# The order of two banks in a feed-forward product, and of a transposition and a tile, in a pipelined transformer block

## The chip, the core and the metric

The kernel runs on one core of a Trainium2 chip. A core has TensorE (PE, matrix products; PEld is its loading of weights), VectorE (DVE), ScalarE (ACT), GpSimd (POOL) and SyncE (SP), which here issues the DMAs. Each engine runs its own list of instructions in order, and semaphores tie the lists together. The metric is device time in microseconds (us) of one execution.

## What is computed

Four layers, each added to its input. The change touches only the first, a transformer block on 64 sequences of 64 rows of width 256, with 16 heads of width 16; then come two recurrent layers and a state-space layer, in another part of the program. Cut to what matters:

```python
attn = softmax(q_is @ k_is.T * scale + causal)         # z @ Wq, z @ Wk_is, z @ Wv_is, 16 heads
is_ctx = (attn @ v_is) @ Wo_is + bo_is
cs_ctx = (softmax(q_is @ k_cs.T * scale) @ v_cs) @ Wo_cs + bo_cs    # 4 condition tokens
gate = sigmoid(concat([is_ctx, cs_ctx]) @ Wgate + bgate)
x = ln(z + gate * cs_ctx + (1 - gate) * is_ctx)        # ln1
x = ln(x + gelu(x @ W1 + b1) @ W2 + b2)                # ln2; W1 is 256 x 1024
return x @ Wout + bout
```

## The kernel before

The 64 sequences are 8 chunks of 8; a chunk is four *pairs*, and a pair of sequences is a block of 128 rows. The program runs *slots*, `slot(c, p)` for chunk c and p = 0 to 3, and each engine has its own `slot` function whose order of calls is the order of its instructions. A slot works on four pairs at once: the attention of pair (c, p), the fused projection of the pair one slot back (`projected`), the first half of the feed-forward of the pair two back (`fed`), and the second layer norm and output of the pair three back (`closed`). Chunks 0, 1 and 7 are written out, and so is the drain, three slots without attention behind chunk 7; chunks 2 to 6 are a hardware loop. Behind the drain comes the rest of the kernel.

On TensorE a slot reads: `scores` (L1137 to L1150), `turn_x1` (two transpositions, L1207), `project` (L1198 to L1202), `ff_up` (L1234), `turn_x2` (two transpositions, L1207 again), in some slots a first tile, `transposes` of the probabilities (L1158, L1161), `out_proj` (L1251), the second tile, `pv` (L1176), `ff_down` (L1243). The tiles are those of the next product with `zT`: values of this chunk for p = 0 (`value_tile`, L1118), keys of the next chunk for p = 2 (`key_tile`, L1101), queries of the next chunk for p = 3 (`query_tile`, L1108); p = 1 has none, and chunk 7 has the values alone. The text calls a slot with tiles a tile slot.

The waits that matter here: a tile is written to banks 4 and 5 of PSUM and waits for `abias_done`, which VectorE's `add_bias` (L1425) sets when it has read those banks. `ff_up` fills bank 6 with the first four columns of tiles of the hidden layer and bank 7 with the other four; bank 6 is also where `ff_down` left its sum, which VectorE's `add_ff` (L1447) reads and then sets `y_done`. `turn_x2` waits for `xh2`, set by VectorE's normalisation of `ln2` (L1462, which stands for two such instructions in a slot: that of `ln2` ahead of `add_bias`, that of `ln1` at the end).

VectorE's slot: maxima (L1389), shift, `add_ff`, moments, sums and products of the softmax, normalisation of `ln2`, `add_bias`, later `copy_pT` (L1418), `fuse` (L1432), `residual`, copies of tiles. ScalarE's slot: `copy_x1` (L1584), the exponentials, eight `gelu` (L1602, each 128 x 128, four per bank, with a table load ahead of them), `copy_x2` (L1592, two, out of bank 3 into `x2T`, which `out_proj` needs), `gate` (L1577), the value tile's copies (L1540) or a key tile's (L1532), then the copies of the transposed probabilities (L1553, L1559), which `pv` needs, and `copy_context`.

Of the kernel before, what the change touches and what calls it, by code (L numbers as in the profile page):

```python
# [32 lines left out]
FT = FF // P  # L33
# [7 lines left out]
def cond_resid_kernel(nc, a, out):  # L41

    ctx = ExitStack()
    with ctx:
        def sem(name):
            return ctx.enter_context(nc.semaphore(name))
# [5 lines left out]
        def carve(*dims):  # L52

            n = 1
            for d in dims:
                n *= d
            v = arena[:, taken[0]:taken[0] + n]
            taken[0] += n
            assert taken[0] <= 52800, taken[0]
            names = "abcd"[:len(dims)]  # L60
            if len(dims) == 1:
                return v
            return v.rearrange(f"p ({' '.join(names)}) -> p {' '.join(names)}",
                               **{n: d for n, d in zip(names, dims)})
# [120 lines left out]
        ff_ps = sem("ff_ps")  # L185
# [32 lines left out]
        gelu_done = sem("gelu_done")  # L218
        y_done = sem("y_done")
# [18 lines left out]
        def apart(eng):  # L238


            eng.sem_inc(passed, 1)
# [68 lines left out]
        u = carve(4, CN)  # L310
# [76 lines left out]
        def since(t, begin):  # L387
            return not isinstance(t, int) or t >= begin
# [533 lines left out]
        def back(c, p, lag):  # L922

            q = c + (p - lag) // PAIRS
            if isinstance(q, int) and not 0 <= q < NCH:
                return None
            return q, (p - lag) % PAIRS

        def opens(c):
            return not isinstance(c, int) or c < NCH  # L930
# [93 lines left out]
        def _(pe):  # L1024
# [79 lines left out]
            def query_tile(n, g, bank):  # L1104
                if since(n, 1):
                    pe.wait_ge(abias_done, PAIRS * n - 1)
                for k in range(KT):
                    x = mm(psum[:, bank + g, :], wq[:, k, g * P:(g + 1) * P], zT[:, k, :], start=k == 0, stop=k == 1)  # L1108
                x.then_inc(kq_ps, 1)
# [12 lines left out]
            def scores(c, p):  # L1122
                u = PAIRS * c + p
                if p == 0:
                    pe.wait_ge(qt_done, KT * (c + 1))
                    pe.wait_ge(ld_kbd, 16 * HG * (c + 1))
                    pe.wait_ge(kcsbd_done, KT * (c + 1))

                pe.wait_ge(pt0_done, u)
                pe.wait_ge(pt1_done, u)  # L1130
                pe.wait_ge(cspt_done, 2 * u)
                pe.wait_ge(ctx_done, u)
                apart(pe)
                for r in range(2):
                    rows = slice(64 * r, 64 * r + 64)
                    for half in range(2):
                        mm(s_ps[half * 64:half * 64 + 64, r, :], mask_l[rows],  # L1137
                           mask_r[rows].unsqueeze(1).broadcast_to([T, HG, T]), start=True, stop=False)
                for g in range(KT):
                    for r in range(2):  # L1140
                        rows = slice(64 * r, 64 * r + 64)
                        for half in range(2):
                            b = 2 * p + half
                            mm(s_ps[half * 64:half * 64 + 64, r, g * 256:(g + 1) * 256],
                               qT[rows, g, b * T:(b + 1) * T],
                               k_bd[rows, g, :, b * T:(b + 1) * T], start=False, stop=g == 1)
                for g in range(KT):
                    for half in range(2):
                        b = 2 * p + half
                        x = mm(cs_ps[half * 64:half * 64 + 64, g * 32:(g + 1) * 32], qT[:, g, b * T:(b + 1) * T],  # L1150
                               kcs_bd[:, g, :, b * NK:(b + 1) * NK], start=True, stop=True)
                x.then_inc(scores_ps, 1)

            def transposes(c, p):
                u = PAIRS * c + p
                pe.wait_ge(p_done, u + 1)
                for i in range(2 * PAIRS):
                    pe.transpose(pT_ps[:, i, :], e[:, i * P:(i + 1) * P], ident)  # L1158
                pe.wait_ge(csp_done, u + 1)
                apart(pe)  # L1160
                pe.transpose(cspT_ps, cs_e.rearrange("p a b -> p (a b)"), ident).then_inc(pt_ps, 1)  # L1161
# [43 lines left out]
            def turn(rows, turned):  # L1205
                for k in range(KT):
                    x = pe.transpose(psum[:, 3, k * P:(k + 1) * P], rows[:, k * P:(k + 1) * P], ident)  # L1207
                x.then_inc(turned, 1)
# [7 lines left out]
            def turn_x2(q, i):  # L1216
                u = PAIRS * q + i
                pe.wait_ge(xh2, u + 1)
                if not (isinstance(u, int) and u == UNITS - 1):
                    pe.wait_ge(x1t_done, KT * (u + 2))  # L1220
                turn(ln2, x2t_ps)

            def ff_up(q, i):
                u = PAIRS * q + i
                pe.wait_ge(x1t_done, KT * (u + 1))
                pe.wait_ge(y_done, u)
                if isinstance(u, int) and u == 0:
                    pe.wait_ge(ld_w, LD_W)
                    pe.wait_ge(vw_done[1], 16)
                for half in range(2):  # L1230
                    for j in range(4):
                        f = 4 * half + j
                        for k in range(KT):
                            x = mm(psum[:, 6 + half, j * P:(j + 1) * P], w1[:, k, f * P:(f + 1) * P], x1T[:, k, :],  # L1234
                                   start=k == 0, stop=k == 1)
                    x.then_inc(ff_ps, 1)

            def ff_down(q, i):
                u = PAIRS * q + i
                for k in range(FT):  # L1240
                    if k % 4 == 0:
                        pe.wait_ge(gelu_done, FT * u + k + 4)
                    x = mm(psum[:, 6, 0:D], hT[:, k, :], w2[:, k, :], start=k == 0, stop=k == FT - 1)  # L1243
                x.then_inc(c_ps, 1)

# [9 lines left out]
            def slot(c, p):  # L1255
                projected, fed, closed = back(c, p, 1), back(c, p, 2), back(c, p, 3)
                if opens(c):
                    scores(c, p)
                if first_slot(c, p, 0):
                    gate_weights()  # L1260
                    bias_rows()
                    for u in range(4):
                        fold_values(u)
                if fed:
                    turn_x1(*fed)
                if projected:
                    project(*projected)
                if first_slot(c, p, 1):
                    fold_values(4)
                    fold_values(5)  # L1270
                if fed:
                    ff_up(*fed)
                if closed:
                    turn_x2(*closed)
                if opens(c):
                    if p == 0:
                        value_tile(c, 0)
                    if p == 2 and before(c, NCH - 1):
                        key_tile(c + 1, 0)
                    if p == 3 and before(c, NCH - 1):  # L1280
                        query_tile(c + 1, 0, 4)
                    transposes(c, p)
                if closed:
                    out_proj(*closed)
                if opens(c):
                    if first_slot(c, p, 1):
                        fold_values(6)
                        fold_values(7)
                    if p == 0:
                        value_tile(c, 1)  # L1290
                    if p == 2 and before(c, NCH - 1):
                        key_tile(c + 1, 1)
                    if p == 3 and before(c, NCH - 1):
                        query_tile(c + 1, 1, 4)
                    pv(c, p)
                if fed:
                    ff_down(*fed)
# [227 lines left out]
        def _(act):  # L1525
# [69 lines left out]
            def gelu(q, i):  # L1595
                u = PAIRS * q + i
                act.wait_ge(c_ps, u)
                for f in range(FT):
                    if f % 4 == 0:
                        act.wait_ge(ff_ps, 2 * u + f // 4 + 1)  # L1600
                    c0 = COL["b1"] + f
                    ac(hT[:, f, :], psum[:, 6 + f // 4, f % 4 * P:(f % 4 + 1) * P], ACT.Gelu,  # L1602
                       bias=cols[:, c0:c0 + 1]).then_inc(gelu_done, 1)
# [149 lines left out]
```

## Time and profile before

| | us |
|---|---|
| median of three runs | 1093.22 (1092.80 to 1093.39) |
| the profiled execution | 1094.54 |
| its span, first to last instruction | 1092.7 |
| TensorE busy in it | 994.4 (91%) |
| VectorE busy | 584.8 (54%) |
| ScalarE busy | 494.6 (45%) |
| GpSimd busy | 187.3 (17%) |

The rows further down are from that execution. A timeline's row is a run of like instructions of one engine, merged: its start and its length in us, the engine, the line of the program, the operation, what is written and read (`arena` is the one big SBUF tensor, `psum` the eight banks), the number of instructions, and in brackets how long the engine was idle just before and which engine's line ended that. Ends of matrix products are modelled, so the length of a row reaches a little into the next row; steps are therefore best read from start to start. A float32 product counts as two instructions.

### The profile page before, as it was taken

What the parts mean: (1) busy time and instruction counts of PE and PEld (TensorE: products, weight loads), DVE (VectorE), ACT (ScalarE), POOL (GpSimd) and SP (SyncE); (2) the same over time, 40 slices, a digit from 0 to 9 for tenths busy, and PEclk for the clock granted to TensorE, in tenths of its full rate; (3) what the DMA queues carried; (4) which work ended last, traced back from release to release, by engine and by line L of the source; (5) the groups of instructions that cost most, each with busy time, mean ns of one, the idle gap of its engine ahead of it and who ended that gap; (6) DMA issues with size and microseconds to landing.
All of it is one profiled execution on the core that took longest, in us unless ns stands there. A gap on an engine that the chain in (4) does not pass through costs nothing. (4 is left out here: it accounts for less than half of the span.)

```text
span 1092.7 us, 25657 instructions
## 1 busy us (share of the span) xinstructions
PE 994.4 (91%) x9326; PEld 731.2 (67%) x9326; DVE 584.8 (54%) x1476; ACT 494.6 (45%) x1293; POOL 187.3 (17%) x343
## 2 busy tenths in 40 slices
PE   6669999999999999999999986899999999998688
PEld 4446776776777777777767775567676766764445
DVE  2545666675675756666756752244444444443364
ACT  0234545454554645464544541444444444442354
POOL 1001222122122222222221221111111111110000
PEclk9778999999999999999999998999999999998789
DMA  8664112101101111121111022900000000000013
GB/s 271 175 177 106 31 39 59 58 22 40 58 19 38 58 41 36 38 58 47 30 38 39 4 85 68 161 14 14 14 14 12 14 14 13 13 14 11 2 39 116
DMA packets 71983, 57.48 MB, mean 53 GB/s; under 512 B 40704, under 2 KB 56576, under 8 KB 71936
## 3 DMA queue, kind: packets, MB, share of 16 engines
q1 hardware_dynamic: 71936, 56.84, 20.5%
q8 instruction: 31, 0.51, 0.2%
q14 instruction: 16, 0.13, 0.0%
HBM read 35.71 MB, written 12.71 MB: 44 GB/s over the span
## 5 line engine op out<-in xcount | busy, mean ns | idle before, releaser
L472 PE MATMUL psum<-arena 128*64 128x384 f32 x1024 | 199.0, 485 | 3.9 <-DVE arena L651 3.3
L1234 PEld LDWEIGHTS psum<-arena 128*128 128x128 f32 x1024 | 116.9, 192 | 17.0 <-issue 13.3
L1234 PE MATMUL psum<-arena 128*128 128x128 f32 x1024 | 121.9, 277 | 5.7 <-DVE arena L1447 4.3
L1243 PE MATMUL psum<-arena 128*128 128x256 f32 x512 | 118.9, 385 | 0.0
L478 PEld LDWEIGHTS psum<-arena 128*64 128x64 f32 x1024 | 69.5, 134 | 68.6 <-issue 68.6
L1243 PEld LDWEIGHTS psum<-arena 128*128 128x128 f32 x512 | 94.6, 190 | 14.3
L1584 ACT ACTIVATE arena<-psum,arena 128x128 f32<-128x128 f32 x64 | 25.8, 453 | 163.6 <-PE psum L1207 163.6
L1389 DVE TENSOR_REDUCE arena<-psum 128x16 f32<-128x1024 f32 x32 | 39.2, 1224 | 111.6 <-PE psum L1150 111.6
L791 ACT ACTIVATE arena<-psum 128x256 f32<-128x256 f32 x64 | 24.6, 384 | 144.6 <-PE psum L472 144.6
L1680 POOL TENSOR_TENSOR arena<-arena 128x1 f32<-128x1 f32 x64 | 35.1, 548 | 317.1 <-DVE arena L1458 317.1
L478 PE MATMUL psum<-arena 128*64 128x128 f32 x1024 | 88.8, 271 | 0.0
L472 PEld LDWEIGHTS psum<-arena 128*64 128x64 f32 x1024 | 66.3, 135 | 27.6 <-issue 26.5
L1602 ACT ACTIVATE arena<-psum,arena 128x128 f32<-128x128 f32 x256 | 71.9, 372 | 21.6 <-PE psum L1234 19.9
L890 POOL COPY arena<-arena 128x128 f32 (+1 forms) x64 | 26.0, 405 | 254.0 <-DVE arena L669 254.0
L633 DVE TENSOR_TENSOR arena<-arena 128x128 f32<-128x128 f32 x64 | 19.1, 298 | 85.1 <-ACT arena L791 84.6
L1418 DVE COPY arena<-psum 128x512 f32<-128x512 f32 x32 | 22.1, 692 | 73.0 <-PE psum L1161 73.0
L1663 POOL TENSOR_TENSOR arena<-arena 128x256 f32<-128x256 f32 x32 | 23.3, 728 | 155.2 <-DVE arena L1425 155.2
L1207 PE MATMUL psum<-arena 128*128 128x128 f32 x128 | 28.1, 302 | 19.5 <-DVE arena L1462 19.5
L1602 ACT ACT_TABLE_LOAD x30 | 38.5, 1283 | 15.8 <-PE psum L1234 15.5
L1545 ACT ACTIVATE arena<-arena 128x1024 f32<-128x1024 f32 x32 | 33.8, 1057 | 22.1 <-DVE arena L1396 21.4
L661 DVE COPY arena<-psum 128x128 f32<-128x128 f32 x64 | 18.7, 292 | 46.5 <-PE psum L510 46.5
L1251 PE MATMUL psum<-arena 128*128 128x128 f32 x256 | 35.9, 284 | 6.7 <-ACT arena L1592 6.7
(168 smaller groups left out, 1957.8 us busy)
## 6 DMA issues: line engine op xcount, KB each, us to landing
arena<-in_xT SPq DMA_DIRECT2D x16, 512.0 KB, 3.6
vw_dram<-arena SPq DMA_DIRECT2D x32, 256.0 KB, 3.9
arena<-vw_dram SPq DMA_DIRECT2D x32, 256.0 KB, 3.9
arena<-arena SPq DMA_DIRECT2D x64, 64.0 KB, 2.4
arena<-in_x_nat SPq DMA_DIRECT2D x8, 512.0 KB, 3.6
arena<-taps_dram SPq DMA_DIRECT2D x2, 2048.0 KB, 18.6
arena<-arena SPq DMA_DIRECT2D x128, 32.0 KB, 2.9
out<-arena SPq DMA_DIRECT2D x16, 256.0 KB, 2.3
```

The lines of the kernel that those rows point to most:

```text
L472: x = mm(psum[64 * h:64 * h + 64, 2 + r, 0:3 * P], src[:, k, :], w[:, k, 0:3, h * P:(h + 1) * P], start=False, stop=w is wh2 and k == 1, s ...
L478: x = mm(psum[64 * h:64 * h + 64, 6 + r, 0:P], src[:, k, :], w[:, k, 3, h * P:(h + 1) * P], start=False, stop=w is wh2 and k == 1, skip_gr ...
L890: pool.tensor_copy(xT_all[:, :, :, bass.ds(t, 1)].rearrange("p k b o -> p k (b o)"), x3s[r]).then_inc(x3all_done, 1)
L1207: x = pe.transpose(psum[:, 3, k * P:(k + 1) * P], rows[:, k * P:(k + 1) * P], ident)
L1234: x = mm(psum[:, 6 + half, j * P:(j + 1) * P], w1[:, k, f * P:(f + 1) * P], x1T[:, k, :], start=k == 0, stop=k == 1)
L1243: x = mm(psum[:, 6, 0:D], hT[:, k, :], w2[:, k, :], start=k == 0, stop=k == FT - 1)
L1251: x = mm(psum[:, 3, m * P:(m + 1) * P], wout[:, k, m * P:(m + 1) * P], x2T[:, k, :], start=k == 0, stop=k == 1)
L1389: dve.tensor_reduce(nmax, s3, AX.X, ALU.max).then_inc(nmax_done, 1)
L1545: ac(e, e, ACT.Exp, scale=SCALE).then_inc(exp_done, 1)
L1584: ac(x1T[:, k, :], psum[:, 3, k * P:(k + 1) * P], ACT.Identity, bias=col("ln1_b", k), scale=col("ln1_g", k)).then_inc(x1t_done, 1)
L1602: ac(hT[:, f, :], psum[:, 6 + f // 4, f % 4 * P:(f % 4 + 1) * P], ACT.Gelu, bias=cols[:, c0:c0 + 1]).then_inc(gelu_done, 1)
L1680: tt(rstd[:, w:w + 1], ve[:, w:w + 1], neg_half, ALU.pow).then_inc(scaled, 1)
```

## The change

Three things change. `ff_up` fills bank 7 first and waits for `y_done` only ahead of bank 6; ScalarE runs its eight gelus in that order, and `ff_down` waits once, for all eight. And in a tile slot `turn_x2` stands behind the first tile instead of ahead of it.

```diff
             def ff_up(q, i):
                 u = PAIRS * q + i
                 pe.wait_ge(x1t_done, KT * (u + 1))
-                pe.wait_ge(y_done, u)
...
-                for half in range(2):
+                for half in (1, 0):
+                    if half == 0:
+                        pe.wait_ge(y_done, u)
...
             def ff_down(q, i):
                 u = PAIRS * q + i
+                pe.wait_ge(gelu_done, FT * (u + 1))
                 for k in range(FT):
-                    if k % 4 == 0:
-                        pe.wait_ge(gelu_done, FT * u + k + 4)
...
                 if fed:
                     ff_up(*fed)
-                if closed:
-                    turn_x2(*closed)
                 if opens(c):
                     if p == 0:
                         value_tile(c, 0)
...
                         key_tile(c + 1, 0)
                     if p == 3 and before(c, NCH - 1):
                         query_tile(c + 1, 0, 4)
+                if closed:
+                    turn_x2(*closed)
+                if opens(c):
                     transposes(c, p)
...
             def gelu(q, i):
                 u = PAIRS * q + i
                 act.wait_ge(c_ps, u)
-                for f in range(FT):
+                for f in (4, 5, 6, 7, 0, 1, 2, 3):
                     if f % 4 == 0:
-                        act.wait_ge(ff_ps, 2 * u + f // 4 + 1)
+                        act.wait_ge(ff_ps, 2 * u + 2 - f // 4)
```

The first place is TensorE in the value slot of chunk 1 (p = 0), from the end of `project` to `out_proj`. L1234 and, in the changed program, L1235 are `ff_up`, L1207 is `turn_x2`, L1118 the first value tile, L1158 and L1161 the transpositions, L1251 `out_proj`. Before:

```order
L1202 MATMUL psum<-arena 128x256
L1234 MATMUL psum<-arena 128x128 [waits y_done,x1t_done]
L1234 MATMUL psum<-arena 128x128 x15
L1207 MATMUL psum<-arena 128x128 [waits x1t_done,xh2]
L1207 MATMUL psum<-arena 128x128
L1118 MATMUL psum<-arena 128x256 [waits abias_done]
L1118 MATMUL psum<-arena 128x256 x3
L1158 MATMUL psum<-arena 128x128 [waits p_done]
L1158 MATMUL psum<-arena 128x128 x7
L1161 MATMUL psum<-arena 64x128 [waits csp_done]
L1251 MATMUL psum<-arena 128x128 [waits x2t_done]
```

Now:

```order
L1202 MATMUL psum<-arena 128x256
L1235 MATMUL psum<-arena 128x128 [waits x1t_done]
L1235 MATMUL psum<-arena 128x128 x7
L1235 MATMUL psum<-arena 128x128 [waits y_done]
L1235 MATMUL psum<-arena 128x128 x7
L1118 MATMUL psum<-arena 128x256 [waits abias_done]
L1118 MATMUL psum<-arena 128x256 x3
L1207 MATMUL psum<-arena 128x128 [waits x1t_done,xh2]
L1207 MATMUL psum<-arena 128x128
L1158 MATMUL psum<-arena 128x128 [waits p_done]
L1158 MATMUL psum<-arena 128x128 x7
L1161 MATMUL psum<-arena 64x128 [waits csp_done]
```

The wait for `y_done` has moved to the middle of the product, and the two transpositions of L1207 from ahead of the four products of the tile to behind them.

The second place is TensorE in the slot after it, p = 1, which has no tile, from `ff_up` to the transpositions. Before:

```order
L1234 MATMUL psum<-arena 128x128 [waits y_done,x1t_done]
L1234 MATMUL psum<-arena 128x128 x15
L1207 MATMUL psum<-arena 128x128 [waits x1t_done,xh2]
L1207 MATMUL psum<-arena 128x128
L1158 MATMUL psum<-arena 128x128 [waits p_done]
```

Now:

```order
L1235 MATMUL psum<-arena 128x128 [waits x1t_done]
L1235 MATMUL psum<-arena 128x128 x7
L1235 MATMUL psum<-arena 128x128 [waits y_done]
L1235 MATMUL psum<-arena 128x128 x7
L1207 MATMUL psum<-arena 128x128 [waits x1t_done,xh2]
L1207 MATMUL psum<-arena 128x128
L1158 MATMUL psum<-arena 128x128 [waits p_done]
```

Here only the wait inside the product has moved. On ScalarE, VectorE, GpSimd and SyncE the instructions keep their order, but for which of the gelus comes first.

## Rows read from the trace of the kernel before

**Rows 1.** Timeline of PE, a query slot, chunk 3, p = 3.

```profile
334.76 0.60 PE L1202 MATMUL psum<-arena 128*128 128x256 f32 x2
335.54 3.81 PE L1234 MATMUL psum<-arena 128*128 128x128 f32 x32 [0.18 <-DVE arena L1447]
340.06 0.44 PE L1207 MATMUL psum<-arena 128*128 128x128 f32 x2 [0.71 <-DVE arena L1462]
340.93 1.99 PE L1108 MATMUL psum<-arena 128*128 128x512 f32 x4 [0.43 <-DVE arena L1425]
342.75 1.04 PE L1158 MATMUL psum<-arena 128*128 128x128 f32 x8
...
343.73 1.06 PE L1251 MATMUL psum<-arena 128*128 128x128 f32 x8
344.62 1.88 PE L1108 MATMUL psum<-arena 128*128 128x512 f32 x4
```

**Rows 2.** Timeline of DVE, the same slot.

```profile
332.44 1.22 DVE L1389 TENSOR_REDUCE arena<-psum 128x16 f32<-128x1024 f32 x1 [4.87 <-PE psum L1150]
...
334.98 0.41 DVE L1447 TENSOR_TENSOR arena<-psum,arena 128x256 f32<-128x256 f32 x1
...
339.60 0.41 DVE L1462 TENSOR_SCALAR arena<-arena 128x256 f32<-128x256 f32 x1
339.92 0.95 DVE L1425 TENSOR_TENSOR arena<-psum,arena 128x768 f32<-128x768 f32 x1
```

**Rows 3.** Windows: stretch, length, busy us of PE, PEld, DVE, ACT, POOL; then PEclk.

```profile
340.93:351.88 10.95, 10.95 (x93) 7.32 (x93) 4.47 (x11) 2.01 (x7) 3.27 (x5) 1.00 0.00 0
675.00:677.00 2.00, 1.71 (x8) 1.42 (x7) 0.25 (x1) 0.00 (x0) 0.00 (x0) 0.50 0.03 8
```

**Rows 4.** Timeline of PE, a loop slot without a tile, chunk 4, p = 1.

```profile
379.50 0.44 PE L1207 MATMUL psum<-arena 128*128 128x128 f32 x2 [0.51 <-DVE arena L1462]
379.77 1.04 PE L1158 MATMUL psum<-arena 128*128 128x128 f32 x8
...
380.92 1.16 PE L1251 MATMUL psum<-arena 128*128 128x128 f32 x8
382.12 0.66 PE L1176 MATMUL psum<-arena 128*32 128x64 f32 x32
```

**Rows 5.** Timeline of ACT, the same slot without a tile.

```profile
380.04 0.82 ACT L1592 ACTIVATE arena<-psum,arena 128x128 f32<-128x128 f32 x2
...
381.03 0.62 ACT L1553 ACTIVATE arena<-psum 128x512 f32<-128x512 f32 x1
```

**Rows 6.** Timeline of PE, a value slot, chunk 4, p = 0.

```profile
360.64 1.99 PE L1118 MATMUL psum<-arena 128*128 128x256 f32 x8 [0.43 <-DVE arena L1425]
...
366.17 0.66 PE L1176 MATMUL psum<-arena 128*32 128x64 f32 x32
```

**Rows 7.** Timeline of ACT, the same value slot.

```profile
362.67 1.65 ACT L1540 ACTIVATE arena<-psum 64x256 f32<-64x256 f32 x4 [1.23 <-PE psum L1118]
364.34 0.60 ACT L1553 ACTIVATE arena<-psum 128x512 f32<-128x512 f32 x1
```

**Rows 8.** Timeline of PE in the drain behind chunk 7.

```profile
648.46 0.59 PE L1202 MATMUL psum<-arena 128*128 128x256 f32 x2
648.89 3.73 PE L1234 MATMUL psum<-arena 128*128 128x128 f32 x32
...
654.55 1.16 PE L1251 MATMUL psum<-arena 128*128 128x128 f32 x8 [1.71 <-ACT arena L1592]
655.55 3.62 PE L1243 MATMUL psum<-arena 128*128 128x256 f32 x16
...
673.23 0.51 PE L1207 MATMUL psum<-arena 128*128 128x128 f32 x2 [2.57 <-DVE arena L1462]
```

**Rows 9.** Timeline of ACT, a written-out slot without a tile, chunk 7, p = 1.

```profile
603.19 1.28 ACT L1602 ACT_TABLE_LOAD   x1 [1.48 <-PE psum L1234]
```

**Rows 10.** Timeline of PE, the same written-out slot.

```profile
607.41 1.16 PE L1251 MATMUL psum<-arena 128*128 128x128 f32 x8 [0.59 <-ACT arena L1592]
```

## What I expect of the change

> **What bounds the kernel now.** I read the page's busy shares, then the timelines of the slots. TensorE is the busiest engine and hardly rests while the slots run; so the question is what its short rests hang on. A slot of chunk 3 that carries a query tile shows it [rows 1, 2]. VectorE works almost without a rest from the end of the scores (332.44) to the end of `add_bias` (339.92 + 0.95 = 340.87), some 8.4 us in its own fixed order: maxima, shift, `add_ff` (L1447), sums, products, the normalisation of `ln2` (L1462), `add_bias` (L1425). TensorE ends the up-projection at 335.54 + 3.81 = 339.35, rests 0.71 us until L1462 is done, turns `ln2` (L1207), rests 0.43 us until L1425 is done, and starts the query tile at 340.93. From there to the end of the next scores it is busy 10.95 of 10.95 us [rows 3]. So a slot is a ring of two arcs: VectorE's chain from the scores to `add_bias`, then TensorE's chain from the first tile to the next scores. Whatever TensorE does inside the first arc is free; whatever it does in the second is paid.
>
> The tile slots repeat this with the same names; the slots without a tile differ. There no tile waits for L1425; `turn_x2` starts on L1462, the transpositions follow 0.27 us later, and `out_proj` starts 1.42 us behind `turn_x2` [rows 4].
>
> **The change part by part.**
>
> The *second bank first* lets the up-projection start without `add_ff`. Its start stands 0.78 us behind the last instruction of `project` (335.54 - 334.76) [rows 1]; in the drain, where nothing holds it, 0.43 us (648.89 - 648.46) [rows 8]. So it starts 0.35 us earlier, and its second half finds `add_ff` done: that ended at 334.98 + 0.41 [rows 2], and half of the product takes 1.9 us. In a tile slot this only lengthens the rest before the tile, since the tile waits for L1425 whatever the product does. In the loop's slots without a tile `turn_x2` waits for L1462, and `copy_x2` (L1592) starts 0.10 us after `turn_x2` ends (380.04 against 379.50 + 0.44) [rows 4, 5]: gain nil. In the slots written out, ScalarE loads the gelu's table only when the first half of the product is there, a wait of 1.48 us [rows 9], so the gelus end later, `copy_x2` follows them, and `out_proj` waits 0.59 us for it [rows 10]. There the 0.35 us reaches the path. Such slots with an `out_proj`, without a tile: one in chunk 1, three in chunk 7. Gain 4 x 0.35 = 1.4 us; bounds nil and 1.4.
>
> The *order of the gelus* costs nothing: eight instructions of one kind in either order. The *single wait of `ff_down`* for all eight costs nothing either: `ff_down` stands behind `out_proj`, which needs `copy_x2`, which ScalarE runs behind all gelus. Only the first two fed slots have no `out_proj`, and one of them has two tiles and the `pv` in between.
>
> The *transposition behind the tile* is what counts. It moves two instructions out of the free arc into the paid one. Bare cost: 0.27 us, the step from `turn_x2` to the transpositions [rows 4]. But its follower moves too. Before, `out_proj` stood 0.98 us behind the first transposition (343.73 - 342.75) with `x2T` long there [rows 1]. Now it stands behind turn, copy on ScalarE and signal, which in a slot without a tile take 1.42 us. So `out_proj` starts 1.42 - 0.98 = 0.44 us later. And an `out_proj` that had to wait runs 1.00 us to the next instruction (655.55 - 654.55) [rows 8] instead of 0.89 (344.62 - 343.73) [rows 1]: another 0.11 us. Together 0.55 us a slot; the ends are 0.27 (the copy hides under the transpositions) and 0.72 (`turn_x2` costs behind a tile the 0.44 us that it is busy [rows 4] and not 0.27). I take 0.55, since the slots without a tile run exactly this sequence.
>
> Behind the late copy on ScalarE stand `gate`, then in a value slot the copy of the first value tile, then the copies of the transposed probabilities that `pv` waits for. Counted from the tile's start: 1.82 to `turn_x2` (as 342.75 - 340.93 [rows 1]), 0.54 to the copy, 0.99 for copy and gate [rows 4, 5], 1.67 for the values [rows 7], 1.09 from the copies to `pv` (382.12 - 381.03) [rows 4, 5]: 6.11 us. Before, `pv` stood 5.53 us behind the tile [rows 6]. So a value slot pays 0.58 us, a little over TensorE's own 0.55. In a key slot one copy of a tile stands there in place of the four for the values, in a query slot none, so the copies are done sooner than in a value slot, and TensorE's own 0.55 holds.
>
> What of VectorE? `fuse` waits for the gate, now later, but stands behind the copy of the transposed probabilities, itself 0.27 us later; VectorE has the room for that: before the maxima of the slot shown it rested 4.87 us [rows 2]. SyncE issues nothing that hangs on `x2T`; POOL's `mix` waits for `add_bias`, which does not move.
>
> Tile slots with a `turn_x2`: the query slot of chunk 0, three in each of chunks 1 to 6, the value slot of chunk 7: 20, of which 7 carry values. 13 x 0.55 + 7 x 0.58 = 11.2 us. Less 1.4: **+9.8 us**.
>
> The profiled execution took 1094.54 us, 1.32 over the median of the three runs; 1104.3 against it is 1103.0 against the median of 1093.22.
>
> One rule is weighed here. The rows show that a tile which waits holds all behind it: until L1425 was done at 340.87 none of the eight transpositions began [rows 1]. Nor would `turn_x2` pass the tile, though its input is ready 0.9 us sooner (339.60 + 0.41 against 340.93) [rows 1, 2]. The Trainium skill, page "TensorE: Matmul & The Clock Gate", section "Architectural detail: the array is 16× 32×32, not 1× 128×128", says that TensorE's queue may draw weight loads, and those alone, ahead of running matmuls. By that rule the loads of `turn_x2` would slip under the tile, and it would cost two steps of the transpositions, an estimate of 2 x 0.98 / 9 = 0.22 us instead of 0.27; the forecast, which is set by the copy, would stay, and the first rival below would come to +3.0 instead of +4.0. No row here shows `turn_x2` behind a tile.
>
> **The rivals.**
>
> *Only the bare transposition is paid.* If `x2T` is ready when the transpositions end, a slot costs 0.27: 20 x 0.27 - 1.4 = +4.0, 1097.2 us. For it: the copy has 0.98 us of transpositions above it. Against: the 1.42 us in every slot without a tile.
>
> *The early half is what sets the slot: faster.* If the up-projection's end, not `add_bias`, released the tile, each of the 29 slots between the first `add_ff` and the last scores would gain 0.35: 10.2 us, 1083.0. It decides from the point where VectorE's chain ends before the product does; now it ends 1.5 us behind it (340.87 against 339.35) and the change takes nothing from it.
>
> *The clock falls.* TensorE now rests from about 339.0 to 340.93, 1.9 us in one piece, where it rested 0.71 and 0.43. The granted clock was 1.00, 2.4 GHz, in the slot; in the drain, behind a rest of 2.57 us before 673.23 [rows 8], it was 0.50, 1.2 GHz, from 675 to 677 [rows 3]. If each tile slot lost it for the transpositions and `out_proj`, 2 us would take 4: 20 x 2 more, about 1143. Against it: behind a rest of 1.71 us in the drain the eight instructions of `out_proj` took 1.16 us [rows 8], as in a slot at the full clock [rows 4]. [...]
>
> *It hides.* If TensorE had a rest between tile and scores that I don't see, the time would stay at 1093; the 10.95 of 10.95 us speak against it.
>
> **How the numbers follow.** The forecast has 0.75, the bare transposition 0.12, the faster case 0.05, the clock 0.04, the hidden one 0.04. Under 0.2%, 2.2 us, a measurement of this kernel can't tell from no change. So faster 0.05, same 0.04, slower 0.91. The range runs from the bare case to 20 x 0.72 - 1.4 (13.0, 1106.2), rounded outward: 1097 to 1107.
>
> **What would show it.** Right: in tile slots one rest before the tile of some 1.7 to 1.9 us released by `add_bias`, `turn_x2` right behind the tile, a wait of `out_proj` for ScalarE's `copy_x2` of about 0.2 us, in value slots also one of `pv` for ScalarE; tile slots 0.55 to 0.58 us longer, the loop's slots without a tile unchanged; the wait for `add_ff` gone. Wrong: tile slots as long as before, the tile starting before `add_bias` has ended, or a granted clock below 1.00 among the slots.

## The result and the profile after

| | before | after |
|---|---|---|
| median, us | 1093.31 (1092.80 to 1094.68, 4 runs) | 1109.15 (1106.12 to 1109.45, 4 runs) |
| profiled execution, us | 1094.54 | 1106.12 |
| its span, us | 1092.7 | 1103.3 |

The changed kernel takes 1.0129 times as long as the kernel before, interval 1.0107 to 1.0151: 15.8 us slower, where 9.8 were forecast, and 2.15 us beyond the upper end of the range (1107).

TensorE's waits while the slots run come first, the longest five of before and then all of after (engine, line, what released it: us in total, times, longest). They replace the pattern of [rows 1, 6]:

```profile
PE psum L1207 <- DVE arena L1462: 16.9, 29, 0.7
PE psum L1234 <- DVE arena L1447: 4.3, 24, 0.2
PE psum L1118 <- DVE arena L1425: 3.0, 7, 0.4
PE psum L1108 <- DVE arena L1425: 3.0, 7, 0.4
PE psum L1101 <- DVE arena L1425: 2.5, 7, 0.5
```

```profile
PE psum L1108 <- DVE arena L1426: 14.0, 7, 2.0
PE psum L1118 <- DVE arena L1426: 12.6, 7, 1.8
PE psum L1101 <- DVE arena L1426: 10.8, 6, 1.9
PE psum L1207 <- DVE arena L1463: 8.4, 9, 0.9
PE psum L1251 <- ACT arena L1593: 0.7, 4, 0.2
```

(From `ff_up` on the lines of after stand one further on: L1234 is L1235, L1425 is L1426, L1462 is L1463.) The wait of `ff_up` for `add_ff` is gone; `turn_x2` (L1207) waits in nine slots without a tile only; and each first tile, query (L1108), value (L1118), key (L1101), waits 1.8 to 2.0 us in one piece for `add_bias`.

Two query slots of after, TensorE's timeline, answering to [rows 1]. The first is of chunk 0, the second of chunk 6:

```profile
109.11 3.73 PE L1235 MATMUL psum<-arena 128*128 128x128 f32 x32
114.83 1.98 PE L1108 MATMUL psum<-arena 128*128 128x512 f32 x4 [1.99 <-DVE arena L1426]
116.65 0.38 PE L1207 MATMUL psum<-arena 128*128 128x128 f32 x2
116.87 1.04 PE L1158 MATMUL psum<-arena 128*128 128x128 f32 x8
...
117.93 1.16 PE L1251 MATMUL psum<-arena 128*128 128x128 f32 x8
118.93 1.88 PE L1108 MATMUL psum<-arena 128*128 128x512 f32 x4
```

```profile
572.25 3.73 PE L1235 MATMUL psum<-arena 128*128 128x128 f32 x32
577.98 2.84 PE L1108 MATMUL psum<-arena 128*128 128x512 f32 x4 [2.00 <-DVE arena L1426]
580.61 0.63 PE L1207 MATMUL psum<-arena 128*128 128x128 f32 x2
581.04 1.70 PE L1158 MATMUL psum<-arena 128*128 128x128 f32 x8
...
582.68 1.06 PE L1251 MATMUL psum<-arena 128*128 128x128 f32 x8
```

Order and rest are the same, yet in the second slot the tile takes 2.84 us for 1.98 and the transpositions 1.70 for 1.04. The windows of after (stretch, length, busy us of PE, PEld, DVE, ACT, POOL; then the granted clock) tell why:

```profile
572.25:575.98 3.73, 3.73 (x33) 3.54 (x31) 3.48 (x8) 3.43 (x7) 1.72 (x3) 1.00 0.66 99
577.98:582.68 4.70, 4.70 (x15) 3.08 (x16) 0.00 (x0) 1.11 (x3) 1.45 (x2) 0.64 0.00 0
599.59:602.51 2.92, 2.92 (x18) 2.66 (x19) 0.00 (x0) 0.67 (x2) 1.46 (x2) 1.00 0.00 1
```

The up-projection ahead of the rest ran at a granted clock of 1.00, 2.4 GHz; from the tile to `out_proj` the mean is 0.64, so most of that stretch ran at 1.2 GHz. The third row is the value slot of chunk 7, whose rest was 1.80 us: no fall. I call this a *fall* of the clock.

To see where the time went, the slots were measured from the last score product (L1150) of one to that of the next, us:

| slot | before | after, without fall | change |
|---|---|---|---|
| key tile (13 with query) | 19.70 | 20.10 | +0.40 |
| query tile | 19.91 | 20.31 | +0.40 |
| value tile (7) | 19.73 | 20.28 | +0.55 |
| no tile, loop (5) | 15.95 | 15.90 | -0.05 |
| no tile, written out (4) | 16.62 | 16.20 | -0.42 |

In the trace of after the query slots of chunks 4, 5 and 6 have a fall, and take 21.8 to 22.0. The stretch from slot (0, 3) to the end of slot (7, 2) takes 525.37 us before and 537.66 after, +12.29. The first slots add 0.5, the last slot gives 0.42 back, and what stands behind it was 1.8 us shorter in this trace: 0.9 of that at the last `out_proj` of the drain, which ran at the lower clock in before and not in after (rows further down), and 0.9 in layers that the change doesn't touch. Together that is the span's +10.6.

### The profile page after: what moved, and what is told of

Its sections match the earlier page's. It is cut to its first block and busy times, and to the rows that moved or that the text cites. A ratio compares the mean times of both kernels' runs of the same rounds, so it can differ in the third digit from the quotient of the medians.

```text
span 1103.3 us, 25610 instructions
## 1 busy us (share of the span) xinstructions
PE 991.7 (90%) x9326; PEld 750.8 (68%) x9326; DVE 585.1 (53%) x1476; ACT 493.7 (45%) x1293; POOL 187.2 (17%) x343
## 5 line engine op out<-in xcount | busy, mean ns | idle before, releaser
L472 PE MATMUL psum<-arena 128*64 128x384 f32 x1024 | 204.5, 487 | 5.0 <-DVE arena L651 4.4
L1235 PEld LDWEIGHTS psum<-arena 128*128 128x128 f32 x1024 | 119.2, 192 | 2.8 <-ACT arena L1585 1.1
L1235 PE MATMUL psum<-arena 128*128 128x128 f32 x1024 | 119.5, 274 | 0.9 <-ACT arena L1585 0.9
L478 PEld LDWEIGHTS psum<-arena 128*64 128x64 f32 x1024 | 79.6, 135 | 59.3 <-issue 34.8
L1243 PE MATMUL psum<-arena 128*128 128x256 f32 x512 | 118.9, 385 | 0.0
L1243 PEld LDWEIGHTS psum<-arena 128*128 128x128 f32 x512 | 94.6, 190 | 14.3
L1585 ACT ACTIVATE arena<-psum,arena 128x128 f32<-128x128 f32 x64 | 25.8, 453 | 163.6 <-PE psum L1207 163.6
L478 PE MATMUL psum<-arena 128*64 128x128 f32 x1024 | 94.3, 272 | 0.0
L472 PEld LDWEIGHTS psum<-arena 128*64 128x64 f32 x1024 | 73.5, 135 | 25.4 <-issue 16.6
L1603 ACT ACTIVATE arena<-psum,arena 128x128 f32<-128x128 f32 x256 | 71.9, 372 | 13.5 <-PE psum L1235 13.2
L1593 ACT ACTIVATE arena<-psum,arena 128x128 f32<-128x128 f32 x64 | 26.0, 462 | 69.2 <-PE psum L1207 69.2
L1101 PE MATMUL psum<-arena 128*128 128x512 f32 x64 | 32.8, 641 | 18.9 <-DVE arena L1426 10.8
L1108 PE MATMUL psum<-arena 128*128 128x512 f32 x64 | 34.3, 664 | 14.0 <-DVE arena L1426 14.0
L1118 PE MATMUL psum<-arena 128*128 128x256 f32 x128 | 32.9, 402 | 14.2 <-DVE arena L1426 12.6
```

The costliest lines, as they stand in the source:

```text
L472: x = mm(psum[64 * h:64 * h + 64, 2 + r, 0:3 * P], src[:, k, :], w[:, k, 0:3, h * P:(h + 1) * P], start=False, stop=w is wh2 and k == 1, s ...
L478: x = mm(psum[64 * h:64 * h + 64, 6 + r, 0:P], src[:, k, :], w[:, k, 3, h * P:(h + 1) * P], start=False, stop=w is wh2 and k == 1, skip_gr ...
L1101: x = mm(psum[:, 4 + g, :], wk[:, k, g * P:(g + 1) * P], zT[:, k, :], start=k == 0, stop=k == 1)
L1118: x = mm(psum[:, 4 + i, b * D:(b + 1) * D], zT[:, k, (2 * i + b) * P:(2 * i + b + 1) * P], wv[:, k, :], start=k == 0, stop=k == 1)
L1593: ac(x2T[:, k, :], psum[:, 3, k * P:(k + 1) * P], ACT.Identity, bias=col("ln2_b", k), scale=col("ln2_g", k)).then_inc(x2t_done, 1)
```

## The experiments

The runs of before beside the first four of these kernels had a median of 1094.87 us, those beside the next four 1095.23, beside the last 1093.74. "Slots" is the stretch from (0, 3) to the end of (7, 2) as above, 525.37 before.

**The change again.** No edit.

> The changed kernel once more, for a second trace. Theory (order and clock): counted from the start of the last score product of one slot to that of the next, key and query slots are 0.40 us longer than before, value slots 0.56, the written-out slots without a tile 0.42 shorter, and a few query slots, those where the granted clock falls behind the 2.0 us rest, some 1.5 us longer still; 1106 to 1109.5 us by how many fall. Rival (the first trace's clock was an accident): no query slot longer than 20.4 us, and the time is 1100 to 1103.

Measured: 1108.49 us (1104.74 to 1111.68), ratio 1.0123, interval 1.0084 to 1.0161. Slots 542.61, +17.24, with six falls: five query slots and one key slot. The tile of that key slot, of chunk 1, in TensorE's timeline of this trace, then the same slot in the first trace of after:

```profile
172.93 2.77 PE L1101 MATMUL psum<-arena 128*128 128x512 f32 x4 [1.88 <-DVE arena L1426]
```

```profile
171.53 1.95 PE L1101 MATMUL psum<-arena 128*128 128x512 f32 x4 [1.88 <-DVE arena L1426]
```

Behind the same rest the clock fell once and not the other time. The other slots have the lengths of the table within 0.05 us. So the lengthening of the tile slots is fixed, and the number of falls varies from run to run.

**Banks and gelus alone.** After, with `turn_x2` put back ahead of the tile:

```
 if fed:
     ff_up(*fed)
+if closed:
+    turn_x2(*closed)
 if opens(c):
     if p == 0:
         value_tile(c, 0)
...
-if closed:
-    turn_x2(*closed)
```

> Only the feed-forward part: second bank first, gelus in that order, one wait of ff_down; turn_x2 stays ahead of the tile. Theory: nothing in tile slots (19.7 to 19.9 us as before), 0.42 us less in each of the four written-out slots without a tile, 0.06 in the loop's five: 2.0 us less, 1091.3 us, and no fall of the clock among the slots, since turn_x2 parts the rest in two. Rival (the longer rest ahead of turn_x2 is what costs): query slots of 21 us and more, 1095 to 1105 us.

Measured: 1091.66 us (1086.97 to 1094.46), ratio 0.9970, interval 0.9948 to 0.9991. Tile slots 19.71, 19.91 and 19.73, as before; written-out slots without a tile 16.21, loop ones 15.90; no fall; slots -1.48. `out_proj` in the slot of [rows 10] now waits 0.17 us, not 0.59:

```profile
606.38 1.16 PE L1251 MATMUL psum<-arena 128*128 128x128 f32 x8 [0.17 <-ACT arena L1592]
```

This half of the change is a small gain, and only where no tile stands. Of the 3.2 us by the medians the slots show 1.48 and the last slot 0.42; the rest isn't shown to be the edit's, since single runs scatter by more.

**The transposition alone.** Before, with only `turn_x2` moved behind the tile (the reverse of the edit above).

> Only turn_x2 behind the tile; ff_up as before, first bank first, so that the rest ahead of the tile is 0.35 us shorter than in the changed kernel (some 1.65 us in query slots instead of 2.0). Theory (the length of the rest decides on the clock): key and query slots +0.40 us, value slots +0.56, 20 slots, 9.1 us in all and no falls, about 1102.4 us. Rival (any rest in one piece will do): the same and several query slots 1.5 us longer on top, 1105 to 1112 us.

Measured: 1102.72 us (1101.57 to 1104.72), ratio 1.0080, interval 1.0052 to 1.0108. Tile slots 20.10, 20.31 and 20.30; slots +9.34 (13 x 0.40 + 7 x 0.57 is 9.2); no fall. Here `ff_up` still starts behind `add_ff`, so the rest is shorter. The query slot of chunk 6 in this kernel:

```profile
569.47 3.81 PE L1234 MATMUL psum<-arena 128*128 128x128 f32 x32 [0.18 <-DVE arena L1448]
574.87 1.99 PE L1108 MATMUL psum<-arena 128*128 128x512 f32 x4 [1.58 <-DVE arena L1426]
```

So the two halves don't add up: one alone gives 3.2 us, the other alone costs 7.9, and both together cost 13.6 in the same comparison. By the slots what doesn't add up is the falls: -1.48 and +9.34 make +7.86, and the two traces of both together have +12.29 with three falls and +17.24 with six. What the first half wins in the up-projection it adds to the rest, 1.58 to 2.00 us, and there the clock falls.

**The rest filled.** After, with six products of one weight tile and one stationary block into a free bank behind `ff_up` in the tile slots. They are additional work that nothing reads (`has_tile` is true in slots with a tile):

```
+def fill(n):
+    for j in range(n):
+        mm(psum[:, 3, 0:P], w1[:, 0, 0:P], x1T[:, 0, :], start=True, stop=True)
...
     ff_up(*fed)
+    if closed and opens(c) and has_tile(c, p):
+        fill(6)
```

> The changed kernel with six idle products (128 x 128 x 128, into bank 3, read by nobody, about 1.4 us) behind ff_up in each tile slot, so that TensorE's rest ahead of the tile shrinks to some 0.6 us while the order and all waits stay. Theory (the rest makes the clock fall): no query slot above 20.4 us, slots 7.1 us longer than before in all, about 1100.4 us. Rival (the falls come from something else, such as the place in time): query slots of 21.8 us remain, 1106 to 1109 us.

Measured: 1102.45 us (1101.57 to 1103.84), ratio 1.0078, interval 1.0052 to 1.0104. Slots +7.71 and no fall, each slot within 0.15 us of the table's third column. The timeline of TensorE in the query slot of chunk 4 of this kernel, where the row of L1244 is the filling (a product in fp32 shows as two) and L1111 the query tile:

```profile
418.24 1.50 PE L1244 MATMUL psum<-arena 128*128 128x128 f32 x12
420.41 1.98 PE L1111 MATMUL psum<-arena 128*128 128x512 f32 x4 [0.66 <-DVE arena L1435]
```

The tile starts when `add_bias` (L1435) is done, as in after, but TensorE rests at most 0.66 us in a tile slot and the clock stays. All four runs (1101.57 to 1103.84) lie below all eight of the changed kernel (1104.74 to 1111.68). So it is the rest that costs the clock. A fall's price follows from the traces: (537.66 - 533.08) / 3 = 1.53 and (542.61 - 533.08) / 6 = 1.59 us; single slots with a fall are 1.5 to 1.7 longer than their like.

**`out_proj` later.** After, with `out_proj` behind the second tile, so that it needn't wait for ScalarE's `copy_x2`:

```
-if closed:
-    out_proj(*closed)
 if opens(c):
 ...
     if p == 3 and before(c, NCH - 1):
         query_tile(c + 1, 1, 4)
+if closed:
+    out_proj(*closed)
+if opens(c):
     pv(c, p)
```

> The changed kernel with out_proj behind the second tile instead of ahead of it, so that the copy of x2T on ScalarE has that tile as cover. Theory (a tile slot pays the two transpositions at 0.22 us, plus 0.18 us because out_proj waits for the copy; in a value slot pv waits for ScalarE's longer queue): key and query slots (less falls of the clock) 0.22 us longer than before instead of 0.40, value slots still 0.56 longer. Rival (what is paid is instructions, not waits): 0.40 and 0.56 as in the changed kernel. Query slots with a fall come on top, as the rest ahead of the tile is unchanged.

Measured: 1104.55 us (1103.33 to 1105.77, two runs), ratio 1.0086, interval 1.0064 to 1.0108. Without a fall key slots take 19.92, query slots 20.12: +0.22 and +0.21 for +0.40. Value slots stay at 20.28; there `pv` (L1176) now waits for ScalarE's copies of the transposed probabilities (L1561):

```profile
372.53 1.05 PE L1251 MATMUL psum<-arena 128*128 128x128 f32 x8
373.86 0.66 PE L1176 MATMUL psum<-arena 128*32 128x64 f32 x32 [0.28 <-ACT arena L1561]
```

Four query slots fell. This splits the 0.40 of key and query slots: 0.22 is `turn_x2` itself, 0.18 the wait of `out_proj`. In value slots a second ring, through ScalarE, sets the length with `out_proj` in either place.

**POOL's `spread_cond` later.** Query slots rest longest, and there POOL spreads condition values (two products) beside VectorE's softmax product (L1410). After, with that behind `mix`:

```
-if p == 3 and before(c, NCH - 1):
-    spread_cond(c + 1)
 if projected:
     mix(*projected)
+if p == 3 and before(c, NCH - 1):
+    spread_cond(c + 1)
+if projected:
     scale(0, *projected, ve1, rstd1)
```

> The changed kernel with GpSimd's spread_cond, which runs in query slots beside VectorE's product of the softmax (1.43 us there, 1.22 in other slots), moved behind mix. Theory (what singles the query slots out is the longest rest, 2.0 us, through that product): the product falls to 1.22 us, the rest to 1.8, query slots without a fall to 20.1 us, and falls are no more common in them than in key and value slots. Rival (the rest is not what singles them out): three or more query slots of 21.5 us and more.

VectorE's product in the query slot of chunk 3, in after and then in this kernel, and this kernel's tile:

```profile
341.92 1.43 DVE L1410 TENSOR_TENSOR arena<-arena 128x1024 f32<-128x1024 f32 x1
```

```profile
345.58 1.23 DVE L1410 TENSOR_TENSOR arena<-arena 128x1024 f32<-128x1024 f32 x1
```

```profile
348.48 1.98 PE L1108 MATMUL psum<-arena 128*128 128x512 f32 x4 [1.79 <-DVE arena L1426]
```

The rest is 1.79 us instead of 2.00, query slots take 20.10 instead of 20.31, and none of the 20 tile slots fell, while 12 of the 21 query slots in the traces of after, its repeat and the later `out_proj` did; slots +6.15. The time itself, 1104.66 us (1100.92 to 1108.45, three runs), ratio 1.0088, interval 1.0058 to 1.0118, doesn't show it, because in this trace the stretch began at 110.18 us, 4.3 later than in after: the slots before it, which the edit doesn't reach and in which the granted clock is below 1.00 in both traces, took longer. So this run supports the cause by its slots, not by its time.

**`add_bias` earlier.** The ring of VectorE's chain names the cure: release the tile sooner. After, with `add_bias` ahead of the softmax's sums in tile slots:

```
+ahead = projected and closed and has_tile(c, p)
+if ahead:
+    add_bias(*projected)
 if opens(c):
     sums(c, p)
 if closed:
     normalise(1, ln2, *closed, rstd2, xh2)
-if projected:
+if projected and not ahead:
     add_bias(*projected)
```

> The changed kernel with VectorE's add_bias in tile slots right behind add_ff and its moments, ahead of the sums. Theory (the tile waits for nothing but add_bias, and turn_x2 behind it is right once the tile can start): the tile starts when ff_up ends, 1.9 us sooner, turn_x2 follows it with hardly a wait, and tile slots are some 1.2 us shorter than before the change, 20 of them and 2.0 for the first bank: about 1067 us, with no falls of the clock. Rival (VectorE's chain is as long in any order, so nothing is won): tile slots of 19.7 us and more, 1091 us or above.

Measured: 1067.94 us (1064.12 to 1070.93), ratio 0.9750, interval 0.9719 to 0.9781. Key, query and value slots 18.45, 18.62, 18.67; no fall. VectorE's and TensorE's timelines in a value slot (L1429 is `add_bias`, L1407 the sums, L1238 `ff_up`, L1121 the tile, L1210 `turn_x2`):

```profile
415.75 0.96 DVE L1429 TENSOR_TENSOR arena<-psum,arena 128x768 f32<-128x768 f32 x1
416.62 1.21 DVE L1407 TENSOR_REDUCE arena<-arena 128x16 f32<-128x1024 f32 x1
```

```profile
414.54 3.73 PE L1238 MATMUL psum<-arena 128*128 128x128 f32 x32
418.11 1.89 PE L1121 MATMUL psum<-arena 128*128 128x256 f32 x8
420.22 0.44 PE L1210 MATMUL psum<-arena 128*128 128x128 f32 x2 [0.22 <-DVE arena L1466]
```

The tile starts as `ff_up` ends, and the rest in front of it is gone. The version is faster than both kernels.

**`add_bias` earlier, in the old order.** The same with `turn_x2` ahead of the tile.

> The same early add_bias with turn_x2 ahead of the tile as before the change (and the second bank first). Theory: turn_x2 now waits 0.95 us longer for the normalisation and holds the tile, so tile slots are 0.3 to 0.4 us longer than before the change; 20 of them less 2.0: about 1098 us. Rival (the early add_bias alone is what pays, not the order of turn_x2): within 5 us of the kernel with turn_x2 behind the tile.

Measured: 1108.71 us (1107.00 to 1110.47), ratio 1.0119, interval 1.0102 to 1.0136. A key slot with a fall (L1104 is its tile), then the `turn_x2` of a query slot without one:

```profile
400.20 3.73 PE L1238 MATMUL psum<-arena 128*128 128x128 f32 x32
405.85 0.43 PE L1210 MATMUL psum<-arena 128*128 128x128 f32 x2 [1.92 <-DVE arena L1465]
406.12 3.55 PE L1104 MATMUL psum<-arena 128*128 128x512 f32 x4
...
427.73 0.44 PE L1210 MATMUL psum<-arena 128*128 128x128 f32 x2 [2.06 <-DVE arena L1465]
```

Now `turn_x2`, at the head, waits 1.92 us for the normalisation that was pushed back, and the released tile stands behind it. Slots without a fall are 0.21 to 0.32 us longer than before (0.3 to 0.4 were expected); eight fell, to 21.7 and more, which I had not reckoned with, and so the time was 10 us over the expectation. Beside the run above, the order of the change is worth 1108.71 - 1067.94 = 41 us once the tile comes free early; eight falls, some 13 us, are in that. The early `add_bias` pays in the order of the change alone: in the old order it made the stretch of the slots 18.9 us longer (+17.44 for -1.48), those falls included.

This trace also shows that the length of the rest doesn't settle which slot falls. All five key slots of the loop fell, with rests of 1.91 to 1.92 us, but of the seven query slots, with 2.06 to 2.07, only two.

**All that stands in front moved.** The early `add_bias` with `out_proj` behind the second tile, and in key and query slots `turn_x2` behind the transpositions too:

```
 if opens(c):
+    if p and has_tile(c, p):
+        transposes(c, p)
 if closed:
     turn_x2(*closed)
 if opens(c):
-    transposes(c, p)
+    if not (p and has_tile(c, p)):
+        transposes(c, p)
```

> The kernel with the early add_bias and turn_x2 behind the tile, with out_proj behind the second tile as well, and in key and query slots turn_x2 also behind the transpositions. Theory (TensorE's waits for the normalisation and for the copy of x2T in these slots are what is left; value slots hang on ScalarE's queue): key and query slots some 0.65 us shorter than with the early add_bias alone (18.45 and 18.62 us there), value slots within 0.1 us of 18.67: 13 x 0.65 = 8.4 us less, about 1059.5 us. Rival (pv or the next maxima now waits for ScalarE or VectorE instead): key and query slots no shorter than 18.4 us.

Measured: 1063.67 us (1061.41 to 1065.12), ratio 0.9729, interval 0.9691 to 0.9766. Query slots 17.87 (-0.75 to the run with the early `add_bias`), key slots 18.01 (-0.44), value slots 18.65: a gain, but 4 us less than expected. By the stretch of the slots, 491.78 for 499.46, it is 7.7 of the 8.4 us expected; here too the slots before that stretch took longer, 2.9 us. It is the fastest version of this study.

## Why the prediction was wrong

**The ring of two arcs was right.** A move from one arc into the other made the tile slots longer, by the same amount every time in each kind of slot; the tile still starts when `add_bias` ends; and the run with the early `add_bias` shows from the other side that this wait is the lever. Of the signs of being right, the one rest released by `add_bias` came (1.8 to 2.0 us), the wait for `add_ff` is gone, and `out_proj` waits 0.18 us for `copy_x2`, which its weight loads show (last row below). Of the signs of being wrong, one came: a granted clock below 1.00 among the slots.

**The tile slots were mis-sized: 0.55 was 0.40.** Three terms made it up. The bare transposition, taken as 0.27, took 116.87 - 116.65 = 0.22. The estimate of 0.22 that the prediction had put beside it rested on the Trainium skill, page "TensorE: Matmul & The Clock Gate", section "Architectural detail: the array is 16× 32×32, not 1× 128×128", by which weight loads may go ahead of running products; the trace agrees, since the first weight load of `turn_x2` starts at 116.22, under the tile, 0.43 us ahead of its product. The way from `turn_x2` to `out_proj`, taken as 1.42 from a slot without a tile, took 117.93 - 116.65 = 1.28. So `out_proj` starts 117.93 - 114.83 = 3.10 us behind the tile, where it started 343.73 - 340.93 = 2.80 [rows 1]: +0.30, not 0.44. The stalled `out_proj` runs 118.93 - 117.93 = 1.00 us to the next instruction, as predicted: +0.11. Together 0.41. Of the 0.14 us by which copy and signal are shorter behind the tile, 0.12 lie ahead of the copy, which starts 117.07 - 116.65 = 0.42 us behind `turn_x2` for 380.04 - 379.50 = 0.54 [rows 4, 5]; why was not settled. ScalarE's copy and TensorE's weight loads in that slot of after:

```profile
117.07 0.81 ACT L1593 ACTIVATE arena<-psum,arena 128x128 f32<-128x128 f32 x2 [2.47 <-PE psum L1207]
```

```profile
116.22 0.14 PEld L1207 LDWEIGHTS psum<-arena 128*128 128x128 f32 x1 [0.24 <-issue]
...
117.93 0.97 PEld L1251 LDWEIGHTS psum<-arena 128*128 128x128 f32 x8 [0.18 <-ACT arena L1593]
```

**The value slots were right.** From tile to `pv` 6.11 us were forecast by way of ScalarE. In the slot of chunk 7 the tile starts at 599.59 and `pv` at 605.70, TensorE's timeline and then ScalarE's (answering to [rows 6, 7]):

```profile
599.59 1.99 PE L1118 MATMUL psum<-arena 128*128 128x256 f32 x8 [1.80 <-DVE arena L1426]
...
605.70 0.66 PE L1176 MATMUL psum<-arena 128*32 128x64 f32 x32
```

```profile
601.84 0.81 ACT L1593 ACTIVATE arena<-psum,arena 128x128 f32<-128x128 f32 x2 [2.28 <-PE psum L1207]
602.54 0.41 ACT L1578 ACTIVATE arena<-arena 128x256 f32<-128x256 f32 x1
602.85 1.63 ACT L1541 ACTIVATE arena<-psum 64x256 f32<-64x256 f32 x4
604.51 0.60 ACT L1554 ACTIVATE arena<-psum 128x512 f32<-128x512 f32 x1
```

That is 6.11 us, and the later `out_proj`, which left value slots at 20.28, confirms that this ring and not `out_proj` sets them. That the sum is exact is luck: to the copy it took 2.25 us for 2.36, from the copies to `pv` 1.19 for 1.09.

**The gain was a little larger.** 0.42 instead of 0.35 in each of the four written-out slots, and 0.05 instead of nil in each of the loop's five. (Of fed slots without an `out_proj` there is one, not two, and its length didn't change: 18.40 and 18.39 us.) Without falls the change so comes to 13 x 0.40 + 7 x 0.55 - 4 x 0.42 - 5 x 0.05, about +7 us. The run with the rest filled, which has the change and no fall, lies 1102.45 - 1094.87 = 7.6 us above before. That is within the range. The profiled execution of after, 1106.12, is within it too, but by luck: the tile term was too large, 0.55 for 0.40 in 13 slots, and three falls that were in no term made up for it.

**The step that failed is the rival of the clock.** The prediction saw the rest of 1.9 us in one piece, and weighed it as all or nothing: every tile slot at half the clock, 1143, chance 0.04. It found two rests in the drain, 1.71 us without a fall and 2.57 with one [rows 3, 8], put all 20 slots, whose rest of 1.9 lay between the two, on the side of the first, and so had the clock at nothing in its sum; it spoke of no case in which some slots fall. In fact rests of 2.0 us in query slots cost the clock in three of seven slots of one trace and five of the other, and a rest of 1.88 in one key slot of the other. Over the traces of after, its repeat, the transposition alone, the later `out_proj`, the later `spread_cond` and the early `add_bias` in the old order, none of the 78 tile slots with a longest rest of 1.4 to 1.83 us fell, and 21 of the 42 with 1.87 to 2.07 did.

Nor do the drain's two rests mark a bound. Behind the one of 2.57 us `out_proj` ran at the lower clock in before, but not in after, where the rest is the same (before, then after):

```profile
674.64 2.08 PE L1251 MATMUL psum<-arena 128*128 128x128 f32 x8 [0.90 <-ACT arena L1592]
```

```profile
685.60 0.44 PE L1207 MATMUL psum<-arena 128*128 128x128 f32 x2 [2.57 <-DVE arena L1463]
686.94 1.16 PE L1251 MATMUL psum<-arena 128*128 128x128 f32 x8 [0.90 <-ACT arena L1593]
```

The rest itself was sized at 1.9 where it is 2.00: the prediction kept the product's length of 3.81 us, but unheld it is 3.73, as in the drain [rows 8] (109.11 + 3.73 = 112.84 to 114.83 in after). And it took the query slot as typical, where L1410 is 0.20 us longer beside POOL; value slots and the loop's key slots rest 1.8 us. It also took 2 us as a fall's price, from the transpositions and `out_proj`; on the mean it is 1.5 to 1.6 and lies on the tile, `turn_x2` and transpositions, while `out_proj` is back at 1.06 us.

The Trainium skill, page "TensorE: Matmul & The Clock Gate", section "HAM oscillation — how this bites in real kernels", says of a kernel whose rests between bursts are longer than these that they cost it the clock at every burst. The traces agree in part: the clock falls behind rests inside a repeating slot here too, already with 1.88 to 2.07 us, but in some repetitions only.

**What stays open.** Falls of three in the one trace and six in the other, at some 1.5 us, make 4.6 and 9.3 us, against the 8.7 us by which the median, 1109.15, lies above before with the sum without falls (1093.31 + 7.1), and the 6.0 by which the changed kernel run again lies above the one with the rest filled. They don't account for it exactly: single runs scatter by some 3 us to either side (before alone 1089.9 to 1097.5 beside these runs), the first slots and the later layers differ from trace to trace, and only profiled runs show their slots. Why one slot falls and its like does not was not settled either. Nor was it tested whether the rest counts in one piece or by its sum: each version without falls also rested less in all ahead of the tile.

## What to carry to other kernels

Where an in-order engine has a waiting instruction, work ahead of it is free up to the length of the wait and work behind it is paid for; before moving anything past the wait, see whether its releaser can come earlier in its own engine's order. Which order is right then depends on which input comes last: with the tile free early, `turn_x2` behind it was 41 us faster here than ahead of it, where with the tile late it was slower. A move that makes TensorE's rests longer can have a second price, the clock, and that is to be reckoned as a number of slots that fall times the price of one, not as all or nothing. Two halves of a change can meet in one rest and cost what neither costs alone, so run each by itself.

## What the runs showed of the hardware

A rest of 2.0 us between stretches at a granted clock of 1.00 was enough, in some slots, for most of the next stretch to run at 1.2 GHz: 0.64 on the mean over the 4.70 us from 577.98. A rest of 1.88 us did so in one trace and not in another, and one of 2.06 us, shown above, did not; no rest of 1.83 us or less in a tile slot did. Where six idle products filled the rest but for 0.66 us, no slot fell. VectorE's product of 128 x 1024 took 1.43 us where POOL's two products began shortly ahead of it, and 1.23 where they came later.
